# Two feed-forward blocks on one core: the bias of the modulated tokens moved from TensorE to GpSimd and VectorE, decoder bias a step later, tile 1 of the output scaled earlier

## The chip, the cores and the metric

One core of a Trainium2 chip runs the whole program. The metric is device time in microseconds (us) of one execution; the number to predict is the median of several executions of the changed kernel.

## What is computed

4096 tokens (64 sequences of 64) of 256 channels pass two layers, each a conditioning and a feed-forward part, added to the input:

```python
# layer 0, conditioning: a style per sequence, demodulation, bias, clip
xm = x * styles[:, None, :]
y = jnp.einsum('blc,oc->blo', xm, weight)
y = y * dcoefs[:, None, :]
y = jnp.clip(y + bias, -CLAMP, CLAMP)
# layer 0, feed-forward: 8-bit tokens, ternary weights, conv over time
h = bit_linear(x, w1)                      # 256 -> 1024, act_quant by token
h = depthwise_conv1d(h, conv_w, conv_b)    # 3 taps
h = jax.nn.silu(h); return bit_linear(h, w2)   # 1024 -> 256
# layer 1: weights decoded from the condition (rank 30), then
h = gelu(x @ absmean(W_fc).T); h = layernorm(h, ln_w, ln_b)
return h @ absmean(W_proj).T
```

The change touches the third and fourth line of the first block: the multiplication by `dcoefs` and the addition of `bias`.

## The kernel before

The tokens are cut into eight groups of 512 (`GT`), each of four tiles of 128 tokens (`TT`). All engines walk through the same software pipeline, `step(0, s)` for s from -1 to 9, and each engine has its own order of work, written out by hand. In step s five groups are in work: `a2` = s+2 is modulated (multiplied by the style) on GpSimd; `a` = s+1 is multiplied by the modulation weight, demodulated and quantised; `b` = s goes through w1, the convolution, silu and the quantisation of the hidden layer; `d` = s-1 through w2, the residual and the first half of layer 1 up to gelu; `e` = s-2 through the last projection, the layer norm statistics and the output. Steps 2 to 6 have all five, but for step 6, which has no `a2`. Step 7 (`FINAL`) and those behind it have no `a`. Where a step has no `e`, filler matmuls (`keep_busy`) take the place of projection work.

TensorE in step s: eight `hidden` chunks of group b (L1298, four matmuls each; a chunk from the fourth on waits for `conv_done` of the chunk whose bank it takes), with the two halves of `modulated(a, u)` behind chunks 3 and 5 (L1254 for the product; L1256 adds the bias, divided by the demodulation, as a matmul of the selector `sel` with `bias_parts`); then `second` (w2, L1344), `transpose_x1` (L1354), `low_rank` (L1366), `spread_z` (L1377, L1382), `transpose_xq` (L1277; its second half writes the bank of z and waits for `z_split`, L1273), `fc` (L1404), `transpose_max` (L1312), `spread_scale` (L1321). Between them `fill(n)` puts n of the 32 projection chunks of group e (L1418, two records each; L1430 closes a tile). `project` of tile t waits for `pbank_free`, which is given by `finish_tile` of the tile two before.

VectorE in step s: `conv` for each chunk (L916, L924), with `demodulate(a, u)` (L866) behind chunks 1 and 3 and `residual(d, u)` (L976) behind 5 and 6; then `clip(a)` (L873) and `quantise(a)` (maximum L876, small operations L883 to L889, scaling L891, L900); `ln_tile(e, 0)` (L1007 to L1014); `hidden_max(b, 0)` (L934); `split_z(d)` (L984), `finish_tile(e, 0)` (L1023); `low_part(a, 0)` (L908); `hidden_max(b, 1)`; `ln_tile(e, 1)`; `hidden_scale(b)` (L942 to L953); `low_part(a, 1)`; `finish_tile(e, 1)`; `hidden_quantise(b)` (L963). In step 1 it also has `decoder_last` (L832 to L836) behind chunk 2, in the middle of the convolution.

GpSimd in step s (`step`, L508): `sum_squares(e, b)` starts when ScalarE has done the first tap of group b (`tap1_done`): seven additions (L481, L485) and four squarings (L472). Then `modulate(a2)` (two multiplications, L402, and the selector, L408), `keep_x1(d)` (four additions, L505), and `inverse_root(e, t)` (L464), one for each tile. In step 0 it rounds the fc and the projection weights (L417 to L421, L430) and adds the decoder bias (L437, two large additions). In step 1 it has `combined_low` (L451) and `centred_proj` (L457).

ScalarE in step s: taps and silu by turns (L578, L585), the copies out of PSUM (L628, L644, L635, L668), gelu (L600), then squares (L611) and the casts of the hidden layer (L658) by turns; the first two taps of the next group stand ahead of the last cast.

Before the first step VectorE works out the demodulation, its split into two parts (`demod_parts`) and the same for the bias (L783 to L795). The demodulation rows are stored to DRAM and loaded again by group, replicated, into `demod_b` (L343 to L349).

## Time and profile before

| | |
|---|---|
| three runs | 383.53, 386.00, 386.69 us (median 386.0) |
| the profiled execution | 382.18 us |
| its span, first to last instruction | 380.4 us |
| mean granted TensorE clock | 0.993 of full |
| busy share: TensorE, VectorE, ScalarE, GpSimd | 93%, 81%, 71%, 47% |

A row of a timeline gives the start in us from the beginning of the span, the length, the engine (PE TensorE, PEld its weight load, DVE VectorE, ACT ScalarE, POOL GpSimd), the line of the kernel, the operation, output and inputs, and the count of merged instructions; a bracket gives idle time ahead of it and what ended it. A row of groups gives busy time and the mean in ns of one. A row of windows gives the stretch, its length, the busy time of each engine and how many instructions, then the granted clock, the DMA share and GB/s. Lengths of TensorE records overlap: the time that one takes in the stream is the distance to the next start.

### The profile page before, as it was taken

The numbers are of one execution on the slowest core, as the hardware profiler recorded it, in microseconds if no ns is written. First come the engines' busy times: TensorE is split into PE (matmuls) and PEld (weight loads), VectorE is DVE, ScalarE is ACT, GpSimd is POOL, SyncE is SP. The second block draws the span as 40 slices with busy tenths as digits, with TensorE's granted clock in tenths as the row PEclk, the third lists the DMA queues.
The fourth block names the chain that finished last, engine by engine and source line by source line (L and its number), as shares of the span: only waits on it lengthen the run. The fifth ranks groups of instructions, "written<-read, shape, count | busy, mean of one in ns | idle before, by whom it ended". The sixth has DMA issues, their size and how long they took to land. (4 is left out here: it accounts for less than half of the span.)

```text
span 380.4 us, 5855 instructions
## 1 busy us (share of the span) xinstructions
PE 354.0 (93%) x1982; PEld 296.6 (78%) x1982; DVE 307.5 (81%) x601; ACT 271.2 (71%) x373; POOL 177.6 (47%) x190
## 2 busy tenths in 40 slices
PE   2989989999869999999999999999999999999995
PEld 2777879778657878787888788878788788778885
DVE  1895997998868989898989898989897975984542
ACT  1636893986799569965997699768986799673800
POOL 3135369415769406950596049703950295022131
PEclk9999989999999999999999999999999999999999
DMA  8996221050005001500142013101200000010011
GB/s 240 418 379 199 57 62 51 0 165 2 2 0 158 10 2 55 146 22 0 57 96 72 0 56 74 38 0 47 68 1 0 24 33 2 1 56 2 0 57 55
DMA packets 17453, 25.73 MB, mean 68 GB/s; under 512 B 2000, under 2 KB 14480, under 8 KB 16656
## 3 DMA queue, kind: packets, MB, share of 16 engines
q1 hardware_dynamic: 16848, 25.16, 20.5%
q8 instruction: 16, 0.26, 0.3%
q10 hardware_dynamic: 576, 0.20, 0.2%
q14 instruction: 13, 0.11, 0.1%
HBM read 21.09 MB, written 4.26 MB: 67 GB/s over the span
## 5 line engine op out<-in xcount | busy, mean ns | idle before, releaser
L1418 PE MATMUL pbank<-wst,gelu 128*128 128x258 f32 x512 | 124.9, 385 | 1.5 <-DVE xs L1023 1.5
L1418 PEld LDWEIGHTS pbank<-wst,gelu 128*128 128x128 f32 x512 | 92.6, 190 | 13.3 <-issue 2.0
L464 POOL TENSOR_TENSOR rstd<-ln_stat,minus_half 128x1 f32<-128x1 f32 x32 | 18.0, 561 | 130.8 <-DVE ln_stat L1014 130.8
L585 ACT ACTIVATE hid<-cv 128x512 f32<-128x512 f32 x64 | 71.3, 1169 | 2.7 <-DVE cv L924 2.1
L916 DVE SCALAR_TENSOR_TENSOR cv<-hbank,convw_s,cv 128x504 f32<-128x504 f32 x64 | 46.8, 740 | 16.8 <-ACT cv L578 16.7
L578 ACT ACTIVATE cv<-hbank,convb_s,convw_s 128x512 f32<-128x512 f32 x64 | 48.0, 773 | 9.2 <-PE hbank L1298 6.8
L658 ACT ACTIVATE hq<-hq_int 128x1024 bf16<-128x1024 int8 x32 | 36.2, 1131 | 24.6 <-DVE hq_int L963 24.6
L1298 PE MATMUL hbank<-xq_hi,w1q 128*128 128x512 f32 x128 | 42.8, 415 | 6.1 <-DVE cv L924 4.9
L485 POOL TENSOR_TENSOR square_sum<-square_sum,square 128x512 f32<-128x512 f32 x36 | 46.3, 1285 | 2.9 <-POOL square_sum L485 0.4
L924 DVE SCALAR_TENSOR_TENSOR cv<-hbank,convw_s,cv 128x504 f32<-128x504 f32 x64 | 46.8, 734 | 0.0
L1298 PE MATMUL hbank<-xq_lo,w1q 128*128 128x512 f32 x128 | 40.2, 395 | 0.0
L963 DVE TENSOR_TENSOR hq_int<-hid,gbank 128x1024 int8<-128x1024 f32 x32 | 37.5, 1214 | 0.8 <-PE gbank L1321 0.8
L934 DVE TENSOR_REDUCE hid_max<-hid 128x256 f32<-128x2048 f32 x16 | 36.5, 2280 | 0.8 <-ACT hid L585 0.7
L600 ACT ACTIVATE gelu<-hbank 128x512 f32<-128x512 f32 x64 | 32.8, 612 | 3.7 <-PE hbank L1404 3.7
L1298 PEld LDWEIGHTS hbank<-xq_hi,w1q 128*128 128x128 f32 x128 | 21.3, 189 | 14.3 <-DVE cv L924 10.2
L1344 PE MATMUL gbank<-w2q,hq 128*128 128x256 bf16 x256 | 29.3, 273 | 0.5 <-ACT hq L658 0.5
L402 POOL TENSOR_TENSOR xm<-xt_in,style 128x512 f32<-128x512 f32 x16 | 17.2, 1095 | 25.0 <-DVE y L900 13.6
L1344 PEld LDWEIGHTS gbank<-w2q,hq 128*128 128x128 bf16 x256 | 24.4, 98 | 5.5 <-issue 1.6
L1298 PEld LDWEIGHTS hbank<-xq_lo,w1q 128*128 128x128 f32 x128 | 24.0, 188 | 5.8
L1254 PE MATMUL gbank<-modw_s,xm 128*128 128x256 f32 x112 | 28.1, 379 | 0.0
L505 POOL TENSOR_TENSOR xs<-x,lnb_proj 128x256 f32<-128x256 f32 x32 | 23.2, 752 | 4.1 <-DVE x L976 4.1
L472 POOL TENSOR_TENSOR square<-gelu 128x512 f32<-128x512 f32 x24 | 24.7, 1042 | 0.0
(162 smaller groups left out, 602.0 us busy)
## 6 DMA issues: line engine op xcount, KB each, us to landing
xt_in<-in_x_t SPq DMA_DIRECT2D x8, 512.0 KB, 6.3
xs<-in_x SPq DMA_DIRECT2D x8, 512.0 KB, 5.9
demod_b<-demod_rows SPq DMA_DIRECT2D x14, 256.0 KB, 4.1
out<-xs SPq DMA_DIRECT2D x7, 512.0 KB, 2.9
xs<-in_dec_w SPq DMA_DIRECT2D x1, 2816.0 KB, 16.4
hid<-in_w_t SPq DMA_DIRECT2D x1, 1024.0 KB, 6.6
xs<-in_dec_w SPq DMA_DIRECT2D x1, 1024.0 KB, 6.7
gelu<-in_w_t SPq DMA_DIRECT2D x1, 1024.0 KB, 8.9
```

The lines of the kernel that those rows point to most:

```text
L485: nc.gpsimd.tensor_tensor(total, total, square[:, c % 4, :], ALU.add)\
L578: nc.scalar.activation(cv[:, c % 4, :], hbank[c % 4][:, :], ACT.Identity, bias=convb_s[:, c:c + 1], scale=convw_s[:, c, 1:2]).then_inc(tap ...
L585: nc.scalar.activation(hid[:, :, c], cv[:, c % 4, :], ACT.Silu).then_inc(silu_done, 1)
L600: nc.scalar.activation(gelu[:, p, c, :], hbank[c % 4][:, :], ACT.Gelu).then_inc(gelu_done, 1)
L658: nc.scalar.activation(hq[:, :, t * P:(t + 1) * P], hq_int[:, t * P:(t + 1) * P, :].rearrange("p t c -> p c t"), ACT.Copy)\
L916: nc.vector.scalar_tensor_tensor(out=o[:, :, 1:SEQ], in0=h[:, :, 0:SEQ - 1], scalar=convw_s[:, c, 0:1], in1=o[:, :, 1:SEQ], op0=ALU.mult, ...
L924: nc.vector.scalar_tensor_tensor(out=o[:, :, 0:SEQ - 1], in0=h[:, :, 1:SEQ], scalar=convw_s[:, c, 2:3], in1=o[:, :, 0:SEQ - 1], op0=ALU.mu ...
L934: nc.vector.tensor_reduce(hid_max[:, half], hid[:, half, :], AX_X, ALU.max, apply_absolute_value=True).then_inc(hid_maxed, 1)
L963: nc.vector.tensor_tensor(hq_int[:, at, :], hid[:, at, :], gbank[0][:, at].unsqueeze(2).broadcast_to([P, P, HC]), ALU.mult)\
L1298: mm = nc.tensor.matmul(hbank[c % 4][:, :], w1q[:, k, c * P:(c + 1) * P], q[:, k, :], start=(m == 0), stop=(m == len(parts) - 1))
L1344: mm = nc.tensor.matmul(gbank[u][:, h * C:(h + 1) * C], hq[:, c, t * P:(t + 1) * P], w2q[:, c, :], start=(c == 0), stop=(c == HC - 1))
L1418: nc.tensor.matmul(pj[:, 0:C + 2], gelu[:, p, c, t * P:(t + 1) * P], wst[:, c, :], start=(c == 0), stop=(c == HC - 1))
```

## The change

The bias is no longer added by matmuls. `bias_parts`, the matmuls of L1236 and L1256 and the VectorE operations that made it (L783, L787, L792, L794) go; `sel` is only made for group 0. For groups 0, 1 and 2 VectorE adds the bias to the whole of y in front of the clip (one addition of 128x1024); for groups 3 to 7 GpSimd does it in two halves (128x512 each) inside `sum_squares`, which in step s handles the squares of group s-2 and now the bias of group s+1. The decoder bias goes from the end of GpSimd's step 0 to step 1, ahead of `modulate` and behind the first tap of group 1. `finish_tile(e, 1)` goes from behind `low_part(a, 1)` to directly behind `ln_tile(e, 1)`. One filler chunk each moves from behind `spread_z` to ahead of it, and from behind `spread_scale` to ahead of it.

```diff
-        bias_s = hid_max[:, 0:C]
-        bias_parts = sb("bias_parts", [P, C], F32R)
+        bias_s = sb("bias_s", [P, C])
...
 def modulate(g):
                         ALU.mult).then_inc(xm_ready, 1)
+                if n > 0:
+                    return
                 pool.wait_ge(consts_ready, 10)
...
 def combined_low():
-                pool.wait_ge(sel_ready, 4)
+                pool.wait_ge(xm_ready, 4 * CK)
...
+            def add_bias(g, u):
+                n = num(g)
+                pool.wait_ge(ld_bias, 16)
+                pool.wait_ge(y_scaled, 2 * n + u + 1)
+                half = y[:, 2 * u:2 * u + 2, :]
+                nc.gpsimd.tensor_tensor(half, half, bias_s[:, :].unsqueeze(1).broadcast_to([P, 2, C]), ALU.add)\
+                  .then_inc(y_half_biased, 1)
...
-            def sum_squares(g, b):
+            def sum_squares(g, b, a):
                 for c in range(HC // 2, HC):
                     square_chunk(g, c)
+                    if c == 6 and a is not None:
+                        add_bias(a, 1)
                     if c > HC // 2:
                         add_square(g, c - 1)
+                    if c == 5 and a is not None:
+                        add_bias(a, 0)
...
 GpSimd, step(j, s):
                     ternary_raw(2, "fc", fc_quant)
+                if s == 1:
+                    pool.wait_ge(tap1_done, HC + 1)
+                    decoder_bias(0)
+                    decoder_bias(1)
                 if a2 is not None:
                     modulate(a2)
                 if isinstance(j, int) and s == 0:
                     scaled_proj()
-                    decoder_bias(0)
-                    decoder_bias(1)
...
 ScalarE, take_first_demod(u):
-                act.wait_ge(bias_split, 1)
+                act.wait_ge(demod_split, 1)
+                act.wait_ge(demod_kept, 1)
...
 VectorE, clip(g):
-                dve.wait_ge(y_scaled, 2 * n + 2)
+                if n < 3:
+                    dve.wait_ge(ld_bias, 16)
+                    dve.wait_ge(y_scaled, 2 * n + 2)
+                    nc.vector.tensor_tensor(y[:, :, :], y[:, :, :],
+                                            bias_s[:, :].unsqueeze(1).broadcast_to([P, TT, C]),
+                                            ALU.add).then_inc(y_biased, 1)
+                    dve.wait_ge(y_biased, n + 1)
+                else:
+                    dve.wait_ge(y_half_biased, 2 * (n - 2))
...
 VectorE, step(j, s):
                     ln_tile(e, 1)
+                    finish_tile(e, 1)
                 if b is not None:
                     hidden_scale(b)
                 if a is not None:
                     low_part(a, 1)
-                if e is not None:
-                    finish_tile(e, 1)
...
 TensorE, modulated(g, u):
-                    pe.wait_ge(sel_ready, n + 1)
-                    mm = nc.tensor.matmul(o, sel[:, t * P:(t + 1) * P], bias_parts[:, :], start=False, stop=True)
...
 TensorE, step(j, s):
                     low_rank(d)
-                fill(2 if b is not None else 3)
+                fill(3)
...
                     spread_z(d)
-                fill(2 if b is not None else 3)
+                fill(1 if b is not None else 3)
...
                     transpose_max(b)
-                fill(3 if b is not None else 0)
+                fill(4 if b is not None else 0)
```

## Rows read from the trace of the kernel before

**Rows 1.** The page, busy time of each engine.
```profile
PE 354.0 (93%) x1982; PEld 296.6 (78%) x1982; DVE 307.5 (81%) x601; ACT 271.2 (71%) x373; POOL 177.6 (47%) x190
```

**Rows 2.** Windows of all engines, one whole step (2 to 3).
```profile
146.00:185.00 39.00, 38.35 (x215) 32.03 (x215) 35.30 (x69) 31.48 (x44) 20.89 (x23) 1.00 0.18 55
```

**Rows 3.** Timeline of TensorE and its loads, step 3, and L1277 of step 2.
```profile
171.76 0.63 PE L1277 MATMUL gbank<-ident,y 128*128 128x128 f32 x4
...
186.86 1.03 PE L1254 MATMUL gbank<-modw_s,xm 128*128 128x256 f32 x4
187.53 0.47 PE L1256 MATMUL gbank<-bias_parts,sel 128*128 128x256 f32 x1
...
188.82 0.63 PE L1298 MATMUL hbank<-xq_hi,w1q 128*128 128x512 f32 x2
189.28 0.62 PE L1298 MATMUL hbank<-xq_lo,w1q 128*128 128x512 f32 x2
...
193.80 0.30 PEld L1298 LDWEIGHTS hbank<-xq_hi,w1q 128*128 128x128 f32 x2 [0.45 <-DVE cv L924]
```

**Rows 4.** Windows of ScalarE alone, first cast to last copy of step 3.
```profile
180.41:203.34 22.93, 22.43 (x28) 1.00 0.33 93
```

**Rows 5.** Windows of VectorE, clip to end of L900, steps 2 to 6.
```profile
162.19:168.09 5.90, 5.73 (x16) 1.00 0.05 16
201.14:207.04 5.90, 5.73 (x17) 1.00 0.10 34
240.09:246.22 6.13, 5.96 (x16) 1.00 0.00 0
279.26:284.16 4.90, 4.73 (x17) 1.00 0.00 0
```

**Rows 6.** Timeline of VectorE, step 2: the first scaling, and `split_z`.
```profile
165.57 0.69 DVE L891 TENSOR_SCALAR y<-y,y_stat 128x256 f32<-128x256 f32 x1
...
170.92 0.69 DVE L984 TENSOR_TENSOR z_parts<-gbank,z_parts 64x512 fp32r<-64x512 f32 x1
```

**Rows 7.** Timeline of GpSimd, end of step 2 and step 3.
```profile
163.33 2.78 POOL L505 TENSOR_TENSOR xs<-x,lnb_proj 128x256 f32<-128x256 f32 x4
...
185.98 1.30 POOL L481 TENSOR_TENSOR square_sum<-square 128x512 f32<-128x512 f32 x1 [0.60 <-issue]
...
196.59 2.70 POOL L485 TENSOR_TENSOR square_sum<-square_sum,square 128x512 f32<-128x512 f32 x2
199.25 2.04 POOL L402 TENSOR_TENSOR xm<-xt_in,style 128x512 f32<-128x512 f32 x2
```

**Rows 8.** Timeline of GpSimd and VectorE, quantisation of step 1.
```profile
86.74 2.65 POOL L451 TENSOR_TENSOR g_parts<-cv,g_parts 32x512 fp32r<-32x512 f32 x2 [9.00 <-ACT cv L620]
...
88.11 1.43 DVE L900 TENSOR_SCALAR y<-y,y_back 128x256 f32<-128x256 f32 x1
```

**Rows 9.** Groups of instructions by form, GpSimd and VectorE additions.
```profile
L485 POOL TENSOR_TENSOR square_sum<-square_sum,square 128x512 f32<-128x512 f32 x36 | 46.3, 1285 | 2.9 <-POOL square_sum L485 0.4
...
L437 POOL TENSOR_TENSOR u_all<-u_all,decb_s 128x1920 f32<-128x1920 f32 x2 | 8.0, 4003 | 0.0
...
L994 DVE TENSOR_TENSOR square_sum<-square 128x512 f32<-128x512 f32 x2 | 1.4, 688 | 0.2 <-ACT square L611 0.2
```

**Rows 10.** Timeline of VectorE, TensorE and ScalarE, steps 0 and 1.
```profile
36.70 0.69 DVE L866 TENSOR_TENSOR y<-gbank,demod_b 128x512 f32<-128x512 f32 x1 [2.48 <-issue]
...
54.12 4.62 PE L1146 MATMUL pbank<-demod_parts 128*128 128x256 f32 x24
...
67.20 1.42 ACT L578 ACTIVATE cv<-hbank,convb_s,convw_s 128x512 f32<-128x512 f32 x2
...
73.89 0.23 DVE L834 CAST u_last_parts<-x 128x128 fp32r<-128x128 f32 x1
...
93.24 0.69 DVE L984 TENSOR_TENSOR z_parts<-gbank,z_parts 64x512 fp32r<-64x512 f32 x1 [1.51 <-ACT z_parts L635]
```

**Rows 11.** Timeline of VectorE, step 7.
```profile
328.05 0.69 DVE L942 TENSOR_REDUCE h_stat<-gbank 128x4 f32<-128x512 f32 x1 [0.24 <-PE gbank L1312]
```

More of the change, by code:

```diff
@@ L187, in adaln_ffn_program @@
         demod_split = sem("demod_split")
-        bias_split = sem("bias_split")
+        y_biased = sem("y_biased")
+        y_half_biased = sem("y_half_biased")
         w1_quant = sem("w1_quant")
@@ L510, in step @@
                 if e is not None and b is not None:
-                    sum_squares(e, b)
+                    sum_squares(e, b, a)
                 if isinstance(j, int) and s == 0:
                     ternary_raw(2, "fc", fc_quant)
+                if s == 1:
+                    pool.wait_ge(tap1_done, HC + 1)
+                    decoder_bias(0)
+                    decoder_bias(1)
                 if a2 is not None:
@@ L781, in _ @@
             nc.vector.tensor_tensor(t2, t2, t1, ALU.mult).then_inc(setup_dve, 1)
-            dve.wait_ge(ld_bias, 16)
-            nc.vector.tensor_tensor(ssum, ssum, bias_s[:, :], ALU.mult).then_inc(demod_step, 1)
             dve.wait_ge(setup_dve, 9)
             nc.vector.tensor_copy(demod_parts[:, :], t2).then_inc(demod_step, 1)
-            dve.wait_ge(demod_step, 4)
-            nc.vector.tensor_tensor(root, ssum, t2, ALU.mult).then_inc(setup_dve, 1)
+            dve.wait_ge(demod_step, 3)
             nc.vector.tensor_tensor(demod_parts[64:128, :], demod_b[64:128, 0, C:2 * C],
@@ L790, in _ @@
             nc.vector.tensor_copy(demod_s, demod_b[0:BATCHES, 0, C:2 * C]).then_inc(demod_kept, 1)
-            dve.wait_ge(setup_dve, 10)
-            nc.vector.tensor_copy(bias_parts[:, :], root).then_inc(demod_step, 1)
-            dve.wait_ge(demod_step, 5)
-            nc.vector.tensor_tensor(bias_parts[64:128, :], demod_b[64:128, 0, 0:C],
-                                    bias_parts[64:128, :].bitcast(F32), ALU.subtract).then_inc(bias_split, 1)
             def weight_scale(n):
@@ L1223, in first_modulated @@
                     for k in range(CK):
-                        nc.tensor.matmul(first_bank(t)[:, 0:C],
-                                         xm[:, k, t * P:(t + 1) * P], modw_s[:, k, :], start=(k == 0), stop=False)
+                        mm = nc.tensor.matmul(first_bank(t)[:, 0:C],
+                                              xm[:, k, t * P:(t + 1) * P], modw_s[:, k, :], start=(k == 0),
+                                              stop=(k == CK - 1))
+                    if t % 2:
+                        mm.then_inc(y_psum, 1)
                 weight_total(0)
@@ L1233, in first_modulated @@
                         mm.then_inc(demod_psum, 1)
-                pe.wait_ge(bias_split, 1)
-                for t in range(TT):
-                    mm = nc.tensor.matmul(first_bank(t)[:, 0:C],
-                                          sel[:, t * P:(t + 1) * P], bias_parts[:, :], start=False, stop=True)
-                    if t % 2:
-                        mm.then_inc(y_psum, 1)
             def modulated(g, u):
@@ L1253, in modulated @@
                     for k in range(CK):
-                        nc.tensor.matmul(o, xm[:, k, t * P:(t + 1) * P], modw_s[:, k, :], start=(k == 0),
-                                         stop=False)
-                    mm = nc.tensor.matmul(o, sel[:, t * P:(t + 1) * P], bias_parts[:, :], start=False, stop=True)
+                        mm = nc.tensor.matmul(o, xm[:, k, t * P:(t + 1) * P], modw_s[:, k, :], start=(k == 0),
+                                              stop=(k == CK - 1))
                 mm.then_inc(y_psum, 1)
```

## The prediction

> **What bounds the kernel now.** I read the page first: TensorE is busy 93% of the span, VectorE 81% [rows 1]. That invites the reading that every matmul taken out is time won. The windows by step come next: in a full step of 39.0 us TensorE is idle for only 0.65 us [rows 2]. But where it is idle tells more than how long. I read its timeline for the place at which it has to wait, and there are two such places in each step. Hidden chunk 7 starts late because its load waits for the convolution on VectorE [rows 3], and the second `transpose_xq` starts at 171.76 [rows 3], 0.15 us after `split_z` on VectorE has ended (170.92 + 0.69 = 171.61) [rows 6]. TensorE fills its stream up to these points, then VectorE sets the time.
>
> The windows of ScalarE show who sets VectorE's time in the convolution: from its first cast on, ScalarE is busy 22.43 of 22.93 us [rows 4]. So the loop that repeats is: casts, taps and silu on ScalarE; the last convolution, clip and quantisation on VectorE; `hidden_max` and `split_z`; `transpose_xq`, fc and `transpose_max` on TensorE; `hidden_scale` and L963 on VectorE; casts. The bias matmuls stand in none of these stretches as the last wait.
>
> The starts of the clip show that the quantisation is in the loop. From 162.19 to 201.14 and from there to 240.09 a step lasts 38.95 us, with a block from clip to `ln_tile` of 5.90 us; from 240.09 to 279.26 it lasts 39.17 us, with a block of 6.13 [rows 5]. 0.23 us more in the block, 0.22 us more in the step. And the block is 4.90 us in step 6, where GpSimd has no `modulate` and `keep_x1` is over before the small operations begin [rows 5]. One us of the usual block is thus waiting for GpSimd.
>
> **How the two engines wait for each other.** Scaling L891 takes 0.34 us alone; the first one takes 0.69 and ends at 166.26, while the four additions of `keep_x1` run from 163.33 to 166.11 [rows 6, 7]. In step 1, L900 takes 1.43 us beside L451, of which two take 2.65 [rows 8]: a scaling on VectorE that is issued while GpSimd computes stands until that instruction is over, and the next one waits for GpSimd's next, by turns. The Trainium skill, page "SBUF — State Buffer", section "Who interferes with whom", says this as a rule: a VectorE instruction in a two-port mode, or with two SBUF inputs against a GpSimd instruction that reads SBUF, and a GpSimd instruction block each other whole, and whichever issues first runs. The trace agrees with the waiting VectorE by the 1.43 us; the other order is a rival below.
>
> **The change part by part, against the profiled execution (382.18 us).**
>
> *Bias matmuls.* 28 records. A record of 512 columns in this format takes (189.28 - 188.82) / 2 = 0.23 us, one of 256 half of it, 0.115 [rows 3]: 3.2 us in all, 0.46 in a step. They stand ahead of chunks 4 and 6. Chunk 7 then still waits for the convolution, which ScalarE paces [rows 3, 4]. Value: 0. Bounds: 0 to -3.2.
>
> *Bias on GpSimd, steps 2 to 6.* One half is an addition of two 128x512 inputs, as L485: 1.285 us, 1.25 from start to start [rows 9]; two, 2.5 us. y is there in time. In step 3 the sums start at 185.98 and end where `modulate` starts, 199.25 [rows 7]; now at 201.75. The second half is done near 196.9, and the clip, due at 201.14, does not wait for it. What was in front of the clip now stands on it: the clip waits for the last sum until 201.6 and ends at 202.25; `modulate`, two of 1.0 us, runs from 202.1 to 204.1; the first small operation L883, due at 203.5, waits until 204.0; `keep_x1`, four of 0.70 [rows 7], runs from 204.1 on, and L887 and three scalings wait for one of them each, about 0.4 us at a time. I get the end of the block at 208.4 in place of 207.04, a block of 7.3 us for 5.9: +1.4. The dropped selector gives back 1.0 us of GpSimd's time and is in this. With a half at 1.0 us (the pace of L402, whose second input is one value repeated [rows 7]) the same working gives +1.0. I take +1.3. Bounds per step: -1.0 (GpSimd's work entirely outside the block, as in step 6) to +2.2 (all eight scalings wait 0.4 us, where now the first does). In step 6 the block also grows by about 1.1, but it starts 1.0 shorter than the others, so TensorE sets that step: 0 (to +1.1).
>
> *Tile 1 and the fillers.* `finish_tile(e, 1)`, 0.4 us, stood right ahead of L963 and now fits where VectorE waits for `transpose_max`; the added filler ahead of `spread_scale` makes that 0.2 later. Net -0.2 a step (-0.4 to +0.2). The filler ahead of `spread_z` covers idle time of TensorE that lies ahead of the wait for `split_z`: 0. So steps 2 to 5: 4 x (1.3 - 0.2) = +4.4.
>
> In step 7 there is no such gap: VectorE waits only 0.24 us for `transpose_max` [rows 11]. The moved `finish_tile` has to wait for GpSimd's root, some 0.7 us behind `ln_tile`, and L942 comes 0.85 later, the quantisation behind it 0.65. Value +0.6 (0 to +0.9).
>
> *Setup and step -1.* Four operations of VectorE go (1.5 us), one addition of 128x1024 comes: two of 128x512 are 2 x 0.69 [rows 9], say 1.25. The clip comes about 0.6 later, since part of what goes lay behind other work. But VectorE waits 2.48 us for the demodulation rows from DRAM in step 0 [rows 10], which do not come sooner. Value 0 (-0.6 to +0.6).
>
> *Step 0.* The addition for group 1, 1.25 us, stands in a row of VectorE work without a gap that leads to the weight scale for which TensorE's 24 fillers wait (54.12) and with them `transpose_max` [rows 10]. Value +1.2 (0.1 if the fillers were not the last wait, to 1.3).
>
> *Decoder bias, step 1.* It starts behind the first tap of group 1 (67.20 + 0.75, start 68.1) and two additions of 3.7 to 4.0 us [rows 9, 10] run to 75.5 or 76. `decoder_last` on VectorE, in the middle of the convolution, has a cast at 73.89 [rows 10], an operation between SBUF tensors like L891; the next, L836, has two SBUF inputs. The cast waits for the second addition, 1.5 to 2 us, L836 for part of `modulate`. VectorE has no gap there. Value +2.1 (0 if it slips through, to 2.8).
>
> *Group 2's addition, step 1.* 1.25 us more ahead of L891, so that L891 meets L451, which only caught L900 before [rows 8]: four waits of about 1 us in place of two. `split_z` would be ready 3.7 us later; 1.51 us of it is hidden by its wait for ScalarE [rows 10]. Value +2.1 (0 to 2.3).
>
> **Sum:** 0 + 1.2 + 2.1 + 2.1 + 4.4 + 0 + 0.6 = +10.4 us, 392.6 for the profiled execution. The median of the runs shown is 386.0, 3.8 above it, so I forecast 386.0 + 10.4 = 396 us, 2.7% slower.
>
> **The rivals.**
>
> *A. TensorE is the bound and the change works: faster.* If the last wait in each step were TensorE's own stream, the five full steps would each give back 0.46 us of bias and up to 0.65 us of idle time [rows 2, 3], 5.5 us, against 1.2 for step 0: 386 - 4 = 382. For it: 93% busy [rows 1]. Against it: the wait for `split_z` at 171.61, and the 0.22 us by which a step follows its block [rows 5]. It decides where the block of clip and quantisation grows by less than about 0.2 us.
>
> *B. GpSimd is the one that waits.* If VectorE's operations mostly issue first, the block keeps its 5.9 us and GpSimd runs later, where it has over 2 us of spare time. Steps 2 to 5 then give -0.8, step 1 about 1, steps 0 and 7 together 1.8: +2, 388. For it: the clip is the longest of the operations concerned, and once it runs GpSimd has to stand. Against it: L891 and L900 are the ones that wait [rows 6, 8], and in the new order the clip is issued while the last sum runs. The same page's rule, that issue order decides, allows both.
>
> *C. Only the steady steps cost, or only the start.* The cast in step 1 slips through, or the block grows by 0.5 instead of 1.3: about +5, 391.
>
> **How the numbers follow.** Forecast 0.62, C 0.16, B 0.12, A 0.10. The range 388 to 400 takes in C, B's edge and the forecast's own upper bounds (step 0 to 1.3, step 1 to 5.1, the block to +1.7). A measurement here tells about 1%, 3.9 us, from no change. Slower by over 1%: the forecast and nearly all of C, 0.76. Within 1%: B and the rest of C, 0.15. Faster: A, 0.09.
>
> **What would show it.** Right: the block from clip to L900 near 7.3 us in steps 2 to 5 and clips some 40 us apart; L834 over 1.5 us long; the `transpose_xq` wait on L984 over 1 us; TensorE's busy share lower by its idle time. Wrong: blocks of 5.9 or less with clips under 38.9 apart (A), or long L402 and L505 instead of long L891 (B).

## The result

The changed kernel takes 398.9 us (median of four executions, 395.1 to 404.4), the kernel before 384.8 us in the same comparison (383.2 to 386.7). The ratio is 1.036, with a 95% interval of 1.030 to 1.043: slower. (Medians here are over all executions; each ratio is taken from the fast executions of both kernels, those within 1.5% of the fastest of the same kernel.) The forecast was 396.0 us with a range of 388 to 400. The profiled execution of after took 399.66 us with a span of 397.8, 17.4 us more than that of before.

Executions of one and the same program differ here by their mean granted TensorE clock. The 29 executions of the kernel before in the comparisons below lie on 378.6 us plus 4.3 us for each 0.01 that the mean clock is short of 1.00 (scatter 1.8 us). Beside each ratio I give the distance to that line, "at equal clock", with the standard error of the executions' mean in brackets. The profiled execution of before had 0.993, that of after 0.974. At equal clock the changed kernel (eight executions in two comparisons) is 10.3 us slower, with a standard error of 0.4; the plain means over all executions, 399.0 and 388.7 us, at a mean clock of 0.976 for both, are as far apart.

The line has two limits. It takes a lower clock that a change itself brings out of that change's account. And executions with the same mean clock need not have lost the same time: two profiled ones at 0.974 below, after and the run without GpSimd's bias, have the same code up to the clip of group 2 and reach it 3.1 us apart. The traces give a firmer measure for the steady steps. From the clip of group 3 to a few us from the end of the span the granted clock is 1.00 in every trace, and four traces whose code is the same there (the changed kernel twice, decoder bias back, fillers) agree within 0.2 us. This stretch is 257.1 us in before and 263.4 in after, 6.2 more; for the experiments it is given as "behind clip 3".

The page of after, busy time of each engine:

```profile
PE 355.6 (89%) x1950; PEld 298.0 (75%) x1950; DVE 322.4 (81%) x600; ACT 271.3 (68%) x373; POOL 186.6 (47%) x193
```

TensorE's busy time has not fallen in spite of 32 records less: in [rows 1] it was 354.0 us. (Of the 32, 28 are the bias matmuls of the steps and four those of group 0 ahead of them.) VectorE has 14.9 us more with one instruction less. Most of that is the same instructions standing longer. The windows of VectorE, from clip to the end of the scaling back, answer to [rows 5] one by one:

```profile
175.09:182.53 7.44, 7.27 (x16) 1.00 0.09 32
215.29:222.77 7.48, 7.31 (x16) 1.00 0.02 8
255.50:263.00 7.50, 7.33 (x16) 1.00 0.00 0
295.81:301.84 6.03, 5.86 (x17) 1.00 0.01 3
```

(A slip in naming: by the code these four clips stand in steps 3, 4, 5 and 6. The prediction and the headings of its rows put those at 162 to 240 us one step too early; the rows are the ones meant, and no term changes, since the clip of step 2, with the same block, stands ahead of them.) The block is 7.44 to 7.50 us where it was 5.90 to 6.13, and 6.03 where it was 4.90. The first columns also give the starts of the clip: 40.20 and 40.21 us from one to the next, where they were 38.95, and 40.31 for 39.17; from the clip of group 3 to the first of these it is 40.67 for 38.92. Inside the second of these blocks, in VectorE's timeline (start, duration, line, operation):

```profile
215.29 1.14 DVE L890 TENSOR_SCALAR y<-y 128x1024 f32<-128x1024 f32 x1
216.47 1.22 DVE L893 TENSOR_REDUCE y_stat<-y 128x4 f32<-128x1024 f32 x1
217.73 0.63 DVE L900 TENSOR_TENSOR y_stat<-y_stat,floor 128x4 f32<-128x4 f32 x1
218.39 0.18 DVE L902 RECIPROCAL y_stat<-y_stat 128x4 f32<-128x4 f32 x1
218.60 0.44 DVE L904 TENSOR_TENSOR y_stat<-y_stat,levels 128x4 f32<-128x4 f32 x1
...
219.17 0.68 DVE L908 TENSOR_SCALAR y<-y,y_stat 128x256 f32<-128x256 f32 x1
219.78 0.68 DVE L912 TENSOR_TENSOR y_back<-y_stat,wstat 128x4 f32<-128x4 f32 x1
220.38 1.42 DVE L908 TENSOR_SCALAR y<-y,y_stat 128x256 f32<-128x256 f32 x3
```

and what GpSimd does meanwhile (the two rows L496 are the added bias, and answer to nothing in [rows 7]; the others do):

```profile
207.47 1.28 POOL L496 TENSOR_TENSOR y<-y,bias_s 128x512 f32<-128x512 f32 x1
...
209.71 1.28 POOL L496 TENSOR_TENSOR y<-y,bias_s 128x512 f32<-128x512 f32 x1
...
213.16 2.73 POOL L487 TENSOR_TENSOR square_sum<-square_sum,square 128x512 f32<-128x512 f32 x2
215.84 2.49 POOL L402 TENSOR_TENSOR xm<-xt_in,style 128x512 f32<-128x512 f32 x2
218.30 2.83 POOL L520 TENSOR_TENSOR xs<-x,lnb_proj 128x256 f32<-128x256 f32 x4
```

The last sum ends at 215.89, and the clip, issued at 215.29, stands until then. An addition of four columns, L900, takes 0.63 us beside `modulate`, L912 takes 0.68 beside `keep_x1`; undisturbed each takes 0.16, as a run below shows. The reduction and the two reciprocals take 1.22 and 0.18 in both. TensorE then pays at the second `transpose_xq`, which answers to the first of [rows 3]:

```profile
226.44 0.63 PE L1288 MATMUL gbank<-ident,y 128*128 128x128 f32 x4 [1.46 <-DVE z_parts L1001]
```

In step 1, after the decoder bias, VectorE's cast answers to the one of [rows 10]:

```profile
78.90 2.19 DVE L843 CAST u_last_parts<-x 128x128 fp32r<-128x128 f32 x1
81.12 1.02 DVE L845 TENSOR_TENSOR u_last_parts<-x,u_last_parts 64x128 fp32r<-64x128 f32 x1
```

GpSimd's rows say why, the second addition of the bias ends at 80.99 and `modulate` follows; the third row is the small sum that [rows 8] showed as L451 and that now stands beside the scalings of that step:

```profile
73.03 7.96 POOL L439 TENSOR_TENSOR u_all<-u_all,decb_s 128x1920 f32<-128x1920 f32 x2 [6.93 <-ACT cv L595]
80.96 2.09 POOL L402 TENSOR_TENSOR xm<-xt_in,style 128x512 f32<-128x512 f32 x2
...
96.06 5.49 POOL L453 TENSOR_TENSOR g_parts<-cv,g_parts 32x512 fp32r<-32x512 f32 x4 [13.01 <-ACT cv L638]
```

Last, the windows of all engines in step 0 (columns: TensorE, its loads, VectorE, ScalarE, GpSimd, then the granted clock):

```profile
35.00:40.00 5.00, 2.89 (x12) 2.17 (x11) 3.08 (x5) 2.75 (x3) 4.91 (x4) 0.93 0.43 122
40.00:45.00 5.00, 5.00 (x21) 4.62 (x21) 3.41 (x6) 1.95 (x3) 0.31 (x1) 0.50 0.40 105
45.00:50.00 5.00, 5.00 (x41) 4.81 (x39) 3.19 (x5) 4.04 (x5) 0.00 (x0) 0.89 0.00 0
```

Between 40 and 45 us TensorE ran at 0.50, 1.2 GHz, and got 21 matmuls done. The same window of before, then that of two runs described below, a kernel that is the kernel before up to this point (hold) and one that is the changed kernel up to this point (tile 1 and the fillers put back):

```profile
40.00:45.00 5.00, 5.00 (x42) 4.83 (x42) 4.68 (x8) 4.14 (x5) 1.22 (x2) 1.00 0.41 105
40.00:45.00 5.00, 5.00 (x24) 4.61 (x22) 3.08 (x5) 2.41 (x3) 0.63 (x2) 0.54 0.44 105
40.00:45.00 5.00, 5.00 (x42) 4.78 (x40) 4.68 (x8) 4.08 (x6) 0.86 (x1) 1.00 0.45 105
```

The low clock here comes and goes with the execution, whichever code stands in step 0. It is in one of four traces with the code of before and in two of five with that of after; so few can't exclude that the change makes it more frequent. From the clip of group 0 to that of group 1 the three other traces that have the kernel before's code there take 26.5 to 28.8 us, where before has 26.5; the four others with the changed kernel's code and no added fillers take 26.6 to 31.8, where after has 31.35.

A second low stretch does follow the change. In step 1 TensorE pauses for 2.95 us, until 83.63, and then has the lower clock. The windows from 80 to 85 of before and of the run that moves the decoder bias alone are:

```profile
80.00:85.00 5.00, 5.00 (x24) 2.96 (x23) 4.86 (x10) 3.51 (x4) 0.00 (x0) 1.00 0.70 209
80.00:85.00 5.00, 2.27 (x7) 1.45 (x7) 4.93 (x8) 2.20 (x4) 2.76 (x4) 0.75 0.01 4
```

In all eight traces with the decoder bias in step 1 there is such a pause, of 2.7 to 3.0 us, and the granted clock is below 1.00 somewhere between 80 and 90 us (after: 0.87 and 0.79 in its two halves, TensorE busy 2.05 of the first 5 us). In the five without it there is no such pause, and the clock from 80 to 90 is 1.00. Neither was in a term of the prediction.

**Where the 17.4 us of the two profiled executions come from.** The lag of one row behind its counterpart, read along VectorE's timeline, gives the place of each part. The first column is this reading, the second is the prediction's term:

```
                                    measured   predicted
step -1 (clip of group 0)             -0.3        0
step 0, convolution                   +3.6        -      TensorE at 0.50
step 0, addition for group 1          +1.25      +1.2
step 0, behind it                     +0.5        -      TensorE below 1.00
step 1, cast and subtraction          +2.7       +2.1
step 1, chunks behind them            +1.6        -      TensorE below 1.00
step 1, addition for group 2          +1.9       +2.1
steps 2 to 5                          +5.4       +4.4
step 6                                +0.2        0
step 7                                +0.7       +0.6
sum                                  +17.5      +10.4
```

5.7 of it lie where TensorE ran at the lower level. What is left is 11.8. Of the 5.7, the 1.6 in step 1 belong to the moved decoder bias, as just shown, and 4.1 to the execution. So the change itself is worth some 13.4 us by these two traces. The medians say 14.1, and the eight executions at equal clock 10.3, where what the change does to the clock is taken out.

### The profile page after: what moved, and what is told of

The parts are those of the page before. It is cut to its first block and busy times, and to the rows that moved or that the text cites. A ratio compares the mean times of both kernels' runs of the same rounds, so it can differ in the third digit from the quotient of the medians.

```text
span 397.8 us, 5806 instructions
## 1 busy us (share of the span) xinstructions
PE 355.6 (89%) x1950; PEld 298.0 (75%) x1950; DVE 322.4 (81%) x600; ACT 271.3 (68%) x373; POOL 186.6 (47%) x193
## 5 line engine op out<-in xcount | busy, mean ns | idle before, releaser
L1309 PE MATMUL hbank<-xq_hi,w1q 128*128 128x512 f32 x128 | 46.9, 449 | 12.8 <-DVE cv L941 11.8
L941 DVE SCALAR_TENSOR_TENSOR cv<-hbank,convw_s,cv 128x504 f32<-128x504 f32 x64 | 46.7, 733 | 0.0
L1309 PE MATMUL hbank<-xq_lo,w1q 128*128 128x512 f32 x128 | 42.2, 412 | 0.0
L1309 PEld LDWEIGHTS hbank<-xq_hi,w1q 128*128 128x128 f32 x128 | 22.6, 197 | 22.7 <-DVE cv L941 18.0
L1355 PE MATMUL gbank<-w2q,hq 128*128 128x256 bf16 x256 | 30.1, 277 | 1.1 <-ACT hq L676 1.1
L1309 PEld LDWEIGHTS hbank<-xq_lo,w1q 128*128 128x128 f32 x128 | 25.5, 199 | 6.4
L402 POOL TENSOR_TENSOR xm<-xt_in,style 128x512 f32<-128x512 f32 x16 | 19.0, 1206 | 19.1 <-DVE y L917 13.8
L1266 PE MATMUL gbank<-modw_s,xm 128*128 128x256 f32 x112 | 26.4, 379 | 0.0
L686 ACT ACTIVATE xq_hi<-gbank 128x512 fp32r<-128x512 f32 x16 | 9.3, 598 | 24.8 <-PE gbank L1288 24.8
```

Of the source, the lines that this page charges most:

```text
L941: nc.vector.scalar_tensor_tensor(out=o[:, :, 0:SEQ - 1], in0=h[:, :, 1:SEQ], scalar=convw_s[:, c, 2:3], in1=o[:, :, 0:SEQ - 1], op0=ALU.mu ...
L1309: mm = nc.tensor.matmul(hbank[c % 4][:, :], w1q[:, k, c * P:(c + 1) * P], q[:, k, :], start=(m == 0), stop=(m == len(parts) - 1))
L1355: mm = nc.tensor.matmul(gbank[u][:, h * C:(h + 1) * C], hq[:, c, t * P:(t + 1) * P], w2q[:, c, :], start=(c == 0), stop=(c == HC - 1))
```

## The experiments

My theory: VectorE's operations between SBUF tensors and GpSimd's instructions exclude each other, whichever waits; in each full step the added bias shifts `modulate` and `keep_x1` onto the quantisation, which sets `transpose_xq`. Rivals: the low clock at the start makes most of the difference; or GpSimd's added work is the price itself, wherever it stands.

**The decoder bias back in step 0**, in the changed kernel.

```diff
-                if s == 1:
-                    pool.wait_ge(tap1_done, HC + 1)
-                    decoder_bias(0)
-                    decoder_bias(1)
...
                     scaled_proj()
+                    decoder_bias(0)
+                    decoder_bias(1)
```

> The changed kernel with the decoder bias back at the end of step 0. Lock theory: the cast and the subtraction of decoder_last wait for nothing (0.23 and 0.29 us in place of 2.19 and 1.02), the convolution of step 1 closes up by 2.7 us, and TensorE, which no longer idles there, keeps its clock, up to 1.6 us more: 3 to 4.5 us less than the changed kernel. Rival, the decoder bias was hidden and only the clock differs: within 1 us of the changed kernel.

397.2 us (392.5 to 408.0) against 390.4 for before in that comparison, ratio 1.023 (1.008 to 1.039), 7.0 us (1.1) above the line at equal clock: 3.3 (1.2) less than the changed kernel. Behind clip 3 nothing differs, 263.4 us. VectorE's timeline:

```profile
80.09 0.23 DVE L841 CAST u_last_parts<-x 128x128 fp32r<-128x128 f32 x1
80.35 0.29 DVE L843 TENSOR_TENSOR u_last_parts<-x,u_last_parts 64x128 fp32r<-64x128 f32 x1
```

The cast is back at 0.23 us and the subtraction at 0.29: 2.7 us in these two rows. From the clip of group 1 to that of group 2 it is 38.77 us for 43.12, 4.35 less. The rest, 1.65, goes with the second low stretch, which is gone: TensorE has 1.00 from 80 to 90 us.

**The decoder bias moved alone**, in the kernel before (the same edit the other way round).

> The kernel before with nothing but the decoder bias moved to step 1. Lock theory: its cast L834 takes about 2 us in place of 0.23 and L836 about 1 in place of 0.29; from clip 1 to clip 2 (37.1 us before) it is 2.7 us more, and up to 1.6 more if TensorE's clock falls in the gap. Rival, the GpSimd addition slips past the cast: no difference.

390.7 us (389.4 to 399.3) against 384.8, ratio 1.017 (1.009 to 1.024), +2.2 (0.7) at equal clock. The long rows come with it:

```profile
78.04 2.20 DVE L836 CAST u_last_parts<-x 128x128 fp32r<-128x128 f32 x1
80.27 1.03 DVE L838 TENSOR_TENSOR u_last_parts<-x,u_last_parts 64x128 fp32r<-64x128 f32 x1
```

Undone it gives 3.3 (1.2), done alone it costs 2.2 (0.7); the two rows, 2.7, lie between. From clip 1 to clip 2 it is 41.30 us here for 37.08 in before, 4.22 more, and 4.35 less where it was undone. So this part is worth 2.7 us by VectorE's waits and, in these traces, about 1.6 more by the lower clock behind TensorE's pause.

**The bias of groups 3 to 7 left out**, so that GpSimd does not add it; the clip waits for the products alone.

```diff
-                    sum_squares(e, b, a)
+                    sum_squares(e, b, None)
...
-                else:
-                    dve.wait_ge(y_half_biased, 2 * (n - 2))
+                if n >= 3:
+                    dve.wait_ge(y_scaled, 2 * n + 2)
```

> The changed kernel with the bias of groups 3 to 7 left out (no additions on GpSimd in steps 2 to 6; groups 0 to 2 keep theirs). Lock theory: the block from clip to the last scaling falls from 7.4 us to below 5.9, since the sums end 2.5 us sooner and the selector is gone; steps 2 to 5 fall from 40.2 to about 38.8, 5 us in all. Rival, the steps are longer for another reason (finish_tile or the fillers): the steps stay at 40 us.

The median is 396.9 us (388.5 to 398.6), but three of the four executions ran at a mean clock of 0.950 to 0.959, so the median says little. The profiled execution took 388.5 us at 0.974, the clock that the changed kernel's also had: 11.2 less. At equal clock the four are 1.3 (0.2) below the kernel before and 11.6 below the changed one. Behind clip 3 it is 255.3 us, 8.1 less than the changed kernel; I had expected 5. The windows of VectorE for the block of step 4, and two rows of its timeline:

```profile
208.55:214.19 5.64, 5.47 (x17) 1.00 0.07 23
```

```profile
208.55 0.69 DVE L890 TENSOR_SCALAR y<-y 128x1024 f32<-128x1024 f32 x1
...
210.54 0.69 DVE L900 TENSOR_TENSOR y_stat<-y_stat,floor 128x4 f32<-128x4 f32 x1
```

The block is 1.84 us shorter than in the changed kernel, and from clip to clip it is 38.79, 38.40, 38.46 and 38.45 us: 1.75 to 1.88 less a step, 7.3 in steps 2 to 5. Some 3.1 of the profiled execution's difference lie ahead of the clip of group 3, which starts at 131.4 us here and at 134.4 and 135.5 in the two profiled executions of the changed kernel; in the runs with the hold and with tile 1 put back, whose code is the changed kernel's up to there, it starts at 131.7 and 131.6. That is the clock, and it is why the 8.1 us are to be read here and not the 11.6. With everything else of the change in place, GpSimd's bias costs 1.8 us a step. The clips are also 0.5 us a step nearer to each other than those of before. That belongs to the edits that stay: tile 1 and the fillers, the selector that is gone (the block is 5.64 for 5.90), and the bias matmuls that are gone; what these two last are worth is worked out with the runs on tile 1.

**The bias of groups 0 to 2 left out**, so that VectorE does not add it.

```diff
-                    nc.vector.tensor_tensor(y[:, :, :], y[:, :, :],
-                                            bias_s[:, :].unsqueeze(1).broadcast_to([P, TT, C]),
-                                            ALU.add).then_inc(y_biased, 1)
-                    dve.wait_ge(y_biased, n + 1)
```

> The changed kernel with VectorE's bias additions for groups 0, 1 and 2 left out (these groups get no bias; groups 3 to 7 keep theirs on GpSimd). The clip of group 0 comes 1.3 us earlier and no more is won there, since VectorE then waits for the demodulation rows; clip 1 comes 1.3 us earlier; in step 1 the scalings meet L451 (its two waits instead of four) and split_z comes about 2 us earlier against its clip 2. In all 3 to 3.5 us at equal clock. Rival, the additions are hidden in both steps: under 1 us at equal clock.

396.7 us (394.7 to 403.3), ratio 1.032 (1.023 to 1.040), 6.1 (1.1) above the line: 4.2 (1.2) less than the changed kernel. Behind clip 3 it is 262.9 us, 0.5 less. The prediction's terms for the groups 1 and 2 are 3.3 together and the rows say 3.1. It agrees, with an error that could not have told 2 from 5.

**GpSimd held until the quantisation is over**, in the changed kernel. `modulate` of the next group and `keep_x1` do not need to run then; they have half a step. GpSimd waits for `xq_ready` of this group and does the root of tile 0 first.

```diff
+                held = a is not None and e is not None
+                if held:
+                    pool.wait_ge(xq_ready, TT * num(a) + TT)
+                    inverse_root(e, 0)
                 if a2 is not None:
                     modulate(a2)
...
-                    for t in range(TT):
+                    for t in range(1 if held else 0, TT):
                         inverse_root(e, t)
```

> The changed kernel, but in steps 2 to 6 GpSimd waits until y is quantised before modulate and keep_x1, with the first root of step ahead of them. No work is taken away, GpSimd's is later. Lock theory: only the clip still waits, for the last sum (0.4 us); the small operations and scalings run at their bare times, the block is 5.2 to 5.4 us and a step 39.0 to 39.3, 4 to 5 us less than the changed kernel. Rival, the step is long because GpSimd's results come late: the steps get longer by the 2 us of delay, or at least no shorter.

387.5 us (386.5 to 389.0), ratio to before 1.003 (0.994 to 1.012); at equal clock 0.7 (0.5) below before and 10.9 below the changed kernel. Behind clip 3 it is 254.0 us, 9.4 less than the changed kernel and 3.1 less than before. All the work of the change is still done, GpSimd's additions too, so the rival that they cost by being done falls. The block, and the rows in it:

```profile
170.23:175.50 5.27, 5.10 (x17) 1.00 0.11 38
```

```profile
208.31 1.15 DVE L894 TENSOR_SCALAR y<-y 128x1024 f32<-128x1024 f32 x1
...
210.75 0.16 DVE L904 TENSOR_TENSOR y_stat<-y_stat,floor 128x4 f32<-128x4 f32 x1
...
211.44 0.32 DVE L912 TENSOR_SCALAR y<-y,y_stat 128x256 f32<-128x256 f32 x1
211.68 0.16 DVE L916 TENSOR_TENSOR y_back<-y_stat,wstat 128x4 f32<-128x4 f32 x1
211.76 0.87 DVE L912 TENSOR_SCALAR y<-y,y_stat 128x256 f32<-128x256 f32 x3
```

Beside the changed kernel's: 0.63 is 0.16, 0.68 is 0.32, the second 0.68 is 0.16, 1.42 is 0.87. Only the clip still stands, because the last sum is still running under it. GpSimd works later:

```profile
214.85 2.05 POOL L402 TENSOR_TENSOR xm<-xt_in,style 128x512 f32<-128x512 f32 x2
216.85 2.81 POOL L520 TENSOR_TENSOR xs<-x,lnb_proj 128x256 f32<-128x256 f32 x4
```

The steps are 38.53, 38.08, 38.11 and 38.03 us. I had expected 4 to 5 us of gain, down to the steps of before, and they went 0.9 below them.

**The same hold in the kernel before.**

> The kernel before with GpSimd held until y is quantised in steps 2 to 6, nothing else. Lock theory: the block from clip to the last scaling falls from 5.9 to 4.9 us. If VectorE alone sets the step, steps 2 to 5 fall by 1.0 us to 37.95; if TensorE's own stream is next, they fall by 0.2 to 0.3 only, as step 6 shows, where the block was 4.9 and TensorE did not wait for split_z. I expect something between: 38.3 to 38.7, 1 to 2.5 us in all.

387.6 us (385.2 to 390.1), ratio 1.010 (1.002 to 1.018), with mean clocks of 0.965 to 0.980; at equal clock 2.9 (0.6) below before. These two have opposite signs, and the trace takes neither side: behind clip 3 it is 256.5 us, 0.6 less than before. From clip to `ln_tile` the block falls from 5.90 to 4.84 and 4.82 us, as expected, but the step from 38.95 only to 38.74 and 38.69, and the first of the four, from the clip of group 3, is 39.19. The windows of all engines of a step show where it stops:

```profile
209.03:247.72 38.69, 38.11 (x216) 31.94 (x215) 34.17 (x70) 31.37 (x43) 20.39 (x22) 1.00 0.16 46
```

TensorE is idle 0.58 us of it. The block has lost 1.1 us and the step 0.25: behind the block another limit stands close by. The prediction's own lower bound for a shorter block, -1.0 a step, was out of reach by this alone.

**Tile 1 and the fillers put back**, in the changed kernel.

```diff
                     ln_tile(e, 1)
-                    finish_tile(e, 1)
...
+                if e is not None:
+                    finish_tile(e, 1)
                 if b is not None:
                     hidden_quantise(b, range(0, 2))
```

and the three `fill` counts as they were.

> The changed kernel with finish_tile of tile 1 and the three filler chunks where they were. By the prediction the move gave 0.2 us a step and cost 0.6 us in step 7: steps 2 to 5 at 40.4 in place of 40.2 us, and the total within 0.5 us at equal clock. By the run without the GpSimd bias (steps of 38.4 to 38.5 against 38.95 before) the moves may be worth up to 0.5 us a step, then the steps are 40.6 to 40.7 and the total 1 to 2 us more.

397.8 us (397.5 to 398.6), ratio 1.035 (1.032 to 1.038). The clips are 40.99, 40.56, 40.48 and 40.52 us apart, 0.3 more a step than in the changed kernel. At 1.2 us over four steps, 0.8 behind clip 3, it can't be told from nothing by times (9.3 for 10.3 above the line, errors of 0.7 and 0.4), only by the clips. Against before, these steps have the change in the bias alone, with the selector: they are 1.6, 1.5 and 1.35 longer from the second on, 1.64 on average over the four.

**Tile 1 and the fillers alone**, in the kernel before.

> The kernel before with finish_tile of tile 1 (not in step 7) and the three filler chunks moved, nothing else. Steps 2 to 5 fall from 38.95 by 0.2 us if only the quantisation of the hidden layer gains (prediction), by up to 0.5 us if the fillers gain too; 1 to 2.5 us faster at equal clock.

383.8 us (382.1 to 391.8), ratio 0.997 (0.991 to 1.003): no difference by times. Behind clip 3 it is 255.6 us, 1.6 less. Steps of 38.67, 38.80, 38.67 and 38.94, 0.15 to 0.28 less than before's. Now `transpose_xq` is what waits, in TensorE's timeline:

```profile
211.75 0.63 PE L1279 MATMUL gbank<-ident,y 128*128 128x128 f32 x4 [0.52 <-DVE z_parts L984]
```

This kernel has the bias matmuls, and it shows what they are worth. Of the two kernels with tile 1 moved and without the matmuls, one has a block of 5.64 us and steps of 38.40 to 38.46 (bias of groups 3 to 7 left out), the other 7.44 to 7.50 and 40.20 to 40.31 (the changed kernel): 1 us in the block is 0.98 us in the step. Here the blocks are 6.04, 5.89 and 6.16 us, for which that relation gives 38.83, 38.68 and 38.95 us, and the steps are 38.80, 38.67 and 38.94. The matmuls' 0.46 us add nothing to a step.

**Hold, tile 1 and fillers in the kernel before**: the bias stays on TensorE, in five rounds.

> The kernel before, with its bias matmuls and its start as they were, plus the hold on GpSimd, plus finish_tile of tile 1 behind its statistics (not in step 7) and the three filler moves. If the bias matmuls cost nothing, steps 2 to 5 are 38.1 us as in the changed kernel with the hold; if TensorE is now the bound, up to 0.46 us longer. In all 3 to 4 us faster than the kernel before at equal clock.

384.0 us (379.7 to 395.6) against 384.8, ratio 0.992 (0.985 to 0.999); at equal clock 5.5 (0.8) below before, and behind clip 3 it is 253.1 us, 4.1 less. By the last two it is the fastest version here; the ratio alone, under 1%, would not establish it. The steps are 38.56, 38.01, 38.03 and 38.04 us. The windows of all engines of the third:

```profile
202.58:240.61 38.03, 37.72 (x216) 31.96 (x215) 34.36 (x70) 31.37 (x43) 20.40 (x22) 1.00 0.16 45
```

and a row of VectorE's timeline, where the clip too is free now:

```profile
202.58 0.68 DVE L877 TENSOR_SCALAR y<-y 128x1024 f32<-128x1024 f32 x1
```

Behind clip 3 the hold alone is worth 0.6 us, tile 1 and the fillers alone 1.6, both together 4.1. That is the sign of two chains with nearly the same length: shortening one uncovers the other. One is VectorE's block into `transpose_xq`. The other, by the code and one wait, goes over tile 1 of the old group: TensorE's projection waits 0.30 us for `finish_tile` (L1023, with the hold L1027) in a step of before and of the hold alone, and no such wait is left in the two kernels with the move. That this wait is the whole of the second chain is argued and not shown.

The same step in the run with the hold in the changed kernel, where the matmuls are gone:

```profile
208.31:246.42 38.11, 37.35 (x212) 31.45 (x211) 34.73 (x70) 31.48 (x44) 22.33 (x24) 1.00 0.15 45
```

TensorE has 0.37 us less to do and is idle 0.76 us for 0.31, and the step is no shorter. The idle time shows as two waits of hidden chunks for VectorE's convolution, 0.51 and 0.25 us, where the kernel with the matmuls has one of 0.29. This pair alone would not prove that the matmuls are free, since with GpSimd's bias the clip also stands 0.46 us longer; the blocks and steps of the run before do.

**Fillers for the clock**, in the changed kernel: 11 more in step -1, 16 in step 0.

```diff
-                    keep_busy(17, pbank[1])
+                    keep_busy(28, pbank[1])
...
+                    if setup == 0 and c == 6:
+                        keep_busy(16, pbank[1])
```

> The changed kernel with 11 more filler matmuls in step -1 and 16 in step 0 ahead of hidden chunk 6, where TensorE idled for 1.45 and 2.11 us. Clock theory: the idle time was what the half clock followed; granted clock 1.0 in the stretch 39 to 46 us, hidden chunk 6 and the decoder matmuls behind it at half the length, 3 to 4 us less. Rival, the lower clock comes from something else: the stretch stays at 0.5 and the time within 1 us, or worse by the fillers.

397.4 us (395.4 to 399.2), ratio 1.028 (1.018 to 1.038); 10.4 (0.4) above the line, as the changed kernel, and 263.6 us behind clip 3. Its windows of all engines:

```profile
35.00:40.00 5.00, 5.00 (x30) 4.46 (x29) 3.75 (x6) 3.85 (x5) 4.82 (x4) 1.00 0.33 104
40.00:45.00 5.00, 5.00 (x39) 4.66 (x37) 2.90 (x6) 2.69 (x4) 1.19 (x2) 1.00 0.46 105
...
50.00:55.00 5.00, 2.99 (x19) 2.77 (x18) 4.73 (x19) 4.79 (x7) 1.38 (x1) 0.78 0.00 0
55.00:60.00 5.00, 5.00 (x25) 5.00 (x25) 4.86 (x8) 3.48 (x5) 4.74 (x4) 0.50 0.17 37
```

TensorE is busy all through 35 to 40, where it had 2.89 of 5 us, and 40 to 45 runs at 1.00 instead of 0.50. The clip of group 1 comes 1.8 us sooner. But that the fillers did it is not shown: without added fillers the traces of two other runs, the bias of groups 3 to 7 left out and the hold, have the changed kernel's code here, 5.00 and 4.60 us of busy time from 35 to 40, and 1.00 from 40 to 45. And 55 to 60, behind 2 us of idle time in 50 to 55, now runs at 0.50, where the changed kernel has 0.63; the mean clock is 0.974 again. By times the fillers gave nothing back that could be measured. The theory of the expectation, that filling these two places returns the lost time, is not borne out, and whether filling 50 to 55 as well would was not tried.

**The changed kernel again**, on the chip of the last comparison.

> The changed kernel as it is, again. If the granted clock differs between executions of the same program and does not come from the change, its times fall on a line against the clock that runs about 9 to 11 us above that of the kernel before (418 us times the missing share of clock above 379 us for the kernel before, fitted to 18 executions); the blocks are 7.4 and the steps 40.2 us as in the first trace.

399.0 us (395.9 to 400.8), ratio 1.035 (1.028 to 1.043). At equal clock it is 10.9 (0.4) above the line. The result repeats, with steps of 40.7, 40.3, 40.2 and 40.2 us and 263.4 us behind clip 3.

## Why the prediction was right, and what it missed

The forecast of 396.0 us lies 2.9 below the measured 398.9. The forecast difference of +10.4 stands against +14.1 by the medians, about 13.4 by the two traces without the low clock of step 0, and 10.3 at equal clock; the last is near because that account leaves out what the change does to the clock. The way, the bound and the mechanism were right, and the sizes on the whole too small. By its steps:

- **What bounds the kernel.** Borne out. Once the block is above 5.6 us the step follows it, 0.98 us for 1, up to 40.2 with one of 7.5, and the bias matmuls are worth nothing: the term 0 with its bound of -3.2. Below that the reading of [rows 5] does not go on: with the hold alone the block is 4.8 and the step only 0.25 shorter. That TensorE is 93% busy [rows 1] said nothing about the matmuls. Rival A needed a block that grows by less than 0.2 us.
- **The block of steps 2 to 5.** Forecast 7.3, measured 7.44 to 7.50, with the clip and the first small operation waiting as worked out. For the rest the sum had L887 (now L904) and three scalings at about 0.4 us each, 1.6; in the block shown it is L904 with 0.28, two scalings with 0.34 and 0.55, and a small operation that was not on the list, L912, with 0.52: 1.7. What [rows 6] and [rows 8] showed of scalings holds for an addition of 4 columns. The Trainium skill, page "SBUF — State Buffer", section "Who interferes with whom", has it in its rule on two SBUF inputs, and on reductions, which never contend; the trace agrees with both, by the 0.63 and the 1.22 us above. L941, whose first input is in PSUM, takes its 0.73 us beside running sums in every step.
- **The size of the bias on GpSimd**, +1.3 a step, was somewhat too small. The term has the dropped selector in it, and so measured, with tile 1 and the fillers put back, it is 1.6. (The 1.8 of the run that leaves GpSimd's bias out has the selector gone on both sides, and its block is 0.26 shorter than before's.) **Tile 1 and the fillers**, -0.2, measured -0.23 and -0.29 by two runs. The sum, +1.1 a step, stands against +1.35.
- **Decoder bias**, +2.1: mechanism right, 2.7 measured in its two rows. The cast waited 1.96 us, within the 1.5 to 2 of the text. The subtraction waited 0.73 for `modulate`, where the sum held only a part. Missed was what VectorE's wait does to TensorE, which pauses and then runs at the lower level: about 1.6 more, 4.35 and 4.22 in all by the two runs. It is the largest part that the sum lacks.
- **Group 2's addition**, +2.1: 1.9 against before's trace. Of this, 1.25 lie ahead of the clip and 0.65 in the block; against the run without the additions little of the 0.65 is left at the next clip (41.32 us for 41.18). **Group 1's**, +1.2: 1.25. **Steps -1, 6 and 7**: -0.3, +0.2 and +0.7 for 0, 0 and +0.6. In step 6 the block grew by 1.13 as said and TensorE's stream hid all but 0.2.
- **Missed altogether: the clock at the start.** 5.7 us of the 17.4 in the profiled executions lie in stretches at the lower level. The prediction took before's profiled execution, with 0.993 nearly undisturbed, as if its clock were the kernel's. 1.6 of the 5.7 come with the decoder bias. The other 4.1 are a difference between two executions: a kernel with before's step 0 shows the same low stretch in another trace, and three with the changed one don't. How disturbed the few executions of a comparison happen to be also moves the medians: that of before was 390.4, 384.8 and 385.2 us in three comparisons. The forecast started from a median of 386.0, and before had 384.8 beside the changed kernel: that hides, by luck, 1.2 of the 3.7 us by which the forecast difference was short.
- **Rival B**, GpSimd as the one that waits: it happens, to a small part. `modulate` takes 2.49 us in the block for 2.05 where it is held back, 0.4 us. VectorE's waits in the same block are 2.6 us together. Its reason (the clip is long) was sound, and its weight was wrong, since GpSimd's queue is never empty there: whenever it ends an instruction its next is ready.

What stays open: why the lower clock of step 0 turns up in some executions and not in others, and what the second chain is. And the equal-clock line is one fit to the executions of before; where it could be held against the traces it was off by up to 3.5 us.

## What to carry to other kernels

Work that an idle engine takes over is not free by its own duration but by what it shifts: list what stood behind it in that engine's queue, and see which of the other engine's rows it will now lie under. When two engines exclude each other, a wait for the end of the critical stretch, ahead of work that has time, is worth more than moving arithmetic about: one such wait took 9.4 us of the steady steps back here with the change still in, and brought the changed kernel to within 1% of the one before. And if two edits are each worth a quarter of a microsecond a step or less, try them together before dropping both.

## What the runs showed of the hardware that I had not expected

- The mean granted clock of a single-core program differs from one execution to the next, from 0.949 to 0.993 in 29 executions of the kernel before, and with it the time from 382 to 401 us. A difference of 1% between two kernels can't be read from single executions here.
- A VectorE addition of 128x4, 0.16 us by itself, takes 0.63 to 0.69 us when GpSimd's 1 us multiplication is under way.
- A pause of TensorE of 2.7 to 3.0 us in step 1, where two VectorE instructions stood 2.7 us longer, was followed by a stretch at the lower clock in every one of the eight traces that have it, and none of the five traces without it has one there.
- Two full queues take turns. Beside the four L453 of step 1, 5.49 us from 96.06 on, three scalings that take 0.87 us take 2.98, and the four of L917 behind them 3.23 for 1.14. That is 4.2 us more for seven scalings, one wait of about 1 us for each of GpSimd's four instructions, and not for each scaling:

```profile
96.09 2.98 DVE L908 TENSOR_SCALAR y<-y,y_stat 128x256 f32<-128x256 f32 x3
99.00 3.23 DVE L917 TENSOR_SCALAR y<-y,y_back 128x256 f32<-128x256 f32 x4
```
